# The attention loop of a fused FFN, attention, FFN kernel in a new order, with packed score banks and DMA transposes

**Trace summary.** One profiled execution on the slowest core, in us unless ns is written; L12 is line 12 of the kernel. 1 busy time (PEld: TensorE's weight loads), 2 busy tenths in 40 slices (PEclk: granted clock), 3 DMA queues, 4 the chain that ended last, 5 costly groups with the idle time before them and its releaser, 6 DMA issues. The chain is left out here.

```text
span 927.7 us, 25748 instructions
## 1 busy us (share of the span) xinstructions
PE 765.4 (82%) x7194; PEld 554.0 (60%) x7225; DVE 667.2 (72%) x2017; ACT 665.5 (72%) x1455; POOL 568.0 (61%) x672
## 2 busy tenths in 40 slices
PE   4889999106979999999999999999999776999980
PEld 4756777104645666666566666666566565667760
DVE  3858888455967777777777777777777357788873
ACT  2356777224879898989988998989899633667761
POOL 4357776232057776778677877678678625577751
PEclk9999999657999999999999999999999955899995
DMA  9111111433121223213231223213220080111115
GB/s 276 45 33 46 45 45 42 105 94 71 43 69 41 54 70 79 61 34 75 68 79 34 57 68 79 48 42 77 70 68 12 1 272 16 34 45 46 48 33 144
DMA packets 54463, 61.93 MB, mean 67 GB/s; under 512 B 8512, under 2 KB 34384, under 8 KB 54416
## 3 DMA queue, kind: packets, MB, share of 16 engines
q1 hardware_dynamic: 49424, 51.12, 21.4%
q0 software_dynamic: 4992, 10.23, 4.1%
HBM read 23.13 MB, written 8.26 MB: 34 GB/s over the span
## 5 line engine op out<-in xcount | busy, mean ns | idle before, releaser
L1061 POOL TENSOR_TENSOR at_Pl<-at_Pf,at_Ph 128x512 f16<-128x512 f32 (+3 forms) x384 | 344.9, 917 | 121.0 <-ACT at_Ph L1110 119.2
L1103 ACT ACTIVATE at_Pf<-at_bank,lnscale,at_unscale 128x512 f32<-128x512 f32 (+3 forms) x384 | 258.5, 673 | 47.1 <-PE at_bank L1213 26.8
L1110 ACT ACTIVATE at_Ph<-at_Pf 128x512 f16<-128x512 f32 (+3 forms) x384 | 196.7, 522 | 0.0
L1228 PE MATMUL at_bank<-at_V,at_Ph 128*128 (+1 forms) x1152 | 149.6, 193 | 12.7 <-POOL at_Pl L1061 10.3
L1357 DVE CUSTOM_DVE_ANT_0 at_mx_masked<-at_bank,maskrow 128x128 bf16<-128x128 f32 (+3 forms) x256 | 122.1, 487 | 40.4 <-PE at_bank L1190 39.4
L1230 PE MATMUL at_bank<-at_V,at_Ph 128*128 (+1 forms) x1152 | 145.7, 194 | 0.0
L1232 PE MATMUL at_bank<-at_V,at_Pl 128*128 (+1 forms) x1152 | 144.7, 195 | 0.0
L1205 PE MATMUL at_bank<-at_QQ,at_KK 128*128 128x512 f16 (+3 forms) x384 | 126.3, 329 | 14.7 <-ACT at_Pf L1103 14.4
L1228 PEld LDWEIGHTS at_bank<-at_V,at_Ph 128*128 128x128 f16 x1152 | 108.6, 98 | 47.5 <-POOL at_Pl L1061 25.2
L1209 PE MATMUL at_bank<-at_QM,at_KM 128*128 128x512 f16 (+3 forms) x384 | 125.4, 326 | 1.1 <-DVE at_QM L1391 1.1
L1230 PEld LDWEIGHTS at_bank<-at_V,at_Ph 128*128 128x128 f16 x1152 | 107.7, 97 | 18.4
(11 more groups left out here) (242 smaller groups left out, 1577.3 us busy)
## 6 DMA issues: line engine op xcount, KB each, us to landing
at_KK<-at_KH SPq DMA_DIRECT2D x64, 128.0 KB, 2.4
f_W<-in_L_ffn_W_dram SPq DMA_DIRECT2D x2, 2048.0 KB, 15.0
f_Yk<-y_rows SPq DMA_DIRECT2D x8, 512.0 KB, 6.0
at_QQ<-at_QH SPq DMA_DIRECT2D x32, 128.0 KB, 2.4
at_QQ<-at_QL SPq DMA_DIRECT2D x32, 128.0 KB, 2.4
at_QM<-at_QH SPq DMA_DIRECT2D x32, 128.0 KB, 2.3
at_KM<-at_KL SPq DMA_DIRECT2D x32, 128.0 KB, 2.4
xn_rows<-f_xn SPq DMA_DIRECT2D x4, 512.0 KB, 10.7
```

Of the source, the lines that this page charges most:

```text
L1061: pool.tensor_tensor(Pl[:, t % RP, 0:cols], Pf[:, t % RF, 0:cols], Ph[:, t % RP, 0:cols], ALU.subtract).then_inc(pl_done, 1)
L1103: act.activation(Pf[:, t % RF, 0:cols], ps_st[t % 2][:, o:o + cols], ACT.Exp, bias=c["lnscale"][:, 0:1], scale=unscale[:, 0:1]).then_inc(e ...
L1110: act.activation(Ph[:, (t - 1) % RP, 0:cols], Pf[:, (t - 1) % RF, 0:cols], ACT.Copy).then_inc(ph_done, 1)
L1228: pe.matmul(out, Ph[:, t % RP, b:b + P], V[:, bass.ds(at + HS, HS + 1)], start=first, stop=False, skip_group_check=True)
```

**Starting point.**

| | before |
|---|---|
| median of 3 runs | 929.33 us (927.65 to 929.81) |
| profiled execution: its time, its span | 929.5 us, 927.7 us |
| TensorE busy (matmuls) | 765.4 us, 82% |
| VectorE busy | 667.2 us, 72% |
| ScalarE busy | 665.5 us, 72% |
| GpSimd busy | 568.0 us, 61% |
| exponential to Pf, 384 instructions | 258.5 us |
| copy to Ph, 384 instructions | 196.7 us |
| low term to Pl, 384 instructions | 344.9 us |

**Computes.**

```python
x = x + 0.5 * _L0_ffn_ref(_layernorm(x), ...)
x = x + _L0_attn_ref(_layernorm(x), w_kv_down, w_kv_up, w_q, w_out)   # x: (2, 1024, 128) fp32
x = x + 0.5 * _L0_ffn_ref(_layernorm(x), ...)

def _L0_attn_ref(x, w_kv_down, w_kv_up, w_q, w_out):      # 16 heads of 64, rank 128
    kv = (x @ w_kv_down) @ w_kv_up
    k, v = kv[..., :1024], kv[..., 1024:]                 # each reshaped to (2, 1024, 16, 64)
    q = (x @ w_q).reshape(Bx, Tx, N_HEAD, HEAD_SIZE)
    att = jnp.einsum('bqhd,bkhd->bhqk', q, k) * HEAD_SIZE ** -0.5
    att = softmax(where(causal, att, -inf))
    y = jnp.einsum('bhqk,bkhd->bqhd', att, v).reshape(Bx, Tx, 1024)
    return y @ w_out
```

**Change tried.** The twelve score pieces of a head are put together in nine banks of 512 columns (128 with 384, and 256 with 256), so that the exponential, the copy and the low term are nine instructions of full width; the two score banks and the rings (Pf now three slots for four, Ph and Pl six) stay. Each engine gets a written-out order for a pair in place of one slot for each head. The high fp16 term of the result is made by ScalarE, the low one by GpSimd; SyncE turns both by four DMA transposes a pair, and the output product is three fp16 products for each block with w_out as two fp16 terms, in the bank (one for each half) that also takes the projections. Preparation takes the maximum of w_out too and splits it in two terms.

```diff
-CHUNKS = [(Q, j, max(j * P, Q * 512), (Q + 1) * 512 - max(j * P, Q * 512)) for Q in range(2) for j in range(4 * Q + 4)]
+CHUNKS = [[(0, 0, 0, 512, 0)],
+          [(0, 1, 128, 384, 0), (0, 3, 384, 128, 384)],
+          [(0, 2, 256, 256, 0), (1, 6, 768, 256, 256)],
+          [(1, 0, 512, 512, 0)],
+          [(1, 1, 512, 512, 0)],
+          [(1, 2, 512, 512, 0)],
+          [(1, 3, 512, 512, 0)],
+          [(1, 4, 512, 512, 0)],
+          [(1, 5, 640, 384, 0), (1, 7, 896, 128, 384)]]
 NC = len(CHUNKS)
+assert sorted((Q, j) for chunk in CHUNKS for Q, j, _, _, _ in chunk) == [(Q, j) for Q in range(2) for j in range(4 * Q + 4)]
+OPENS = ((0, 0), (1, 6))
+DONE_AT = (3, NC)
 MAXES = [(i, k0, min((i + 1) * P - k0, 512)) for i in range(QT) for k0 in range(0, (i + 1) * P, 512)]
-assert len(MAXES) == NC
-MAX_AT = [2, 2, 1, 2, 1, 2, 1, 1, 0, 0, 0, 0]
...
-LAG = 4
-RF = 4
+NM = len(MAXES)
+RS = 2
+RF = 3
 RP = 6
-assert NC % RF == 0 and NC % RP == 0 and LAG == 4
+FREE = 6
+assert 2 * NC % RS == 0 and NC % RF == 0 and 2 * NC % RP == 0 and NM % 2 == 0
...
-        wo = sb("wo", [P, NP, D])
+        wo_h = sb("wo_h", [P, NP, D], FP16)
+        wo_l = sb("wo_l", [P, NP, D], FP16)
...
-        ps_pr = banks[6]
         ps_shift = ps_mx[1][0:2 * QT, 0:P]
-        ps_yT = banks[7][:, :]
-        ps_proj = (ps_pr[:, :], ps_yT)
+        ps_misc = banks[6:8]
...
         y_own = sem("y_own")
...
+            def build_qq(sp, n, g):
+                sp.wait_ge(low_done, 4 * n + 2)
+                for s in range(2):
+                    own, other = halves_of(s)
+                    sp.dma_start(QQ[g][s][own, :], QH[own, :]).then_inc(qk_stack[s], 16)
+                    sp.dma_start(QQ[g][s][other, :], QL[own, :]).then_inc(qk_stack[s], 16)
+            def build_kk(sp, n, g):
+                sp.wait_ge(low_done, 4 * n + 4)
+                for s in range(2):
+                    own, other = halves_of(s)
+                    sp.dma_start(KK[g][s][own, :], KH[own, :]).then_inc(qk_stack[s], 16)
+                    sp.dma_start(KK[g][s][other, :], KH[own, :]).then_inc(qk_stack[s], 16)
...
+            def turn_y(sp, n, half):
+                sp.wait_ge(o_done, FREE + 2 * n + half - 1)
+                sp.nop(nofuse=True)
+                sp.wait_ge(y_done, 4 * n + 2 * half + 2)
+                sp.nop(nofuse=True)
+                for dst, src in ((yhT, yh), (ylT, yl)):
+                    sp.dma_start_transpose(dst[:, half, :, :], src[:, half, :, :].rearrange("p i d -> p (i d)")).then_inc(yT_done[half], 16)
+            def pair_sync(sp, n, g, first=False, last=False, more=True):
+                if not last:
+                    build_qq(sp, n + 1, 1 - g)
+                    build_kk(sp, n + 1, 1 - g)
+                    if more:
+                        load_weights(sp, n + 2)
+                if not first:
+                    turn_y(sp, n - 1, 0)
+                    turn_y(sp, n - 1, 1)
+                if not last:
+                    build_qm(sp, n + 1, 0)
+                    build_qm(sp, n + 1, 1)
             sp.wait_ge(wl_done, 4)
...
-        def slot_pool(pool, n, s, last=False):
-            for t, (Q, j, q0, cols) in enumerate(CHUNKS):
-                k = NC * (2 * n + s) + t
-                pool.wait_ge(ph_done, k + 1)
-                wait(pool, pv_ps, k - RP + 1)
-                pool.tensor_tensor(Pl[:, t % RP, 0:cols], Pf[:, t % RF, 0:cols], Ph[:, t % RP, 0:cols],
-                                   ALU.subtract).then_inc(pl_done, 1)
-                if t == SPLIT_MAX_AT and not last:
-                    split_max(pool, 2 * n + s + 1)
+        def low_of_P(pool, n, s, t):
+            k = NC * (2 * n + s) + t
+            pool.wait_ge(ph_done, k + 1)
+            wait(pool, pv_ps, k - RP + 1)
+            pool.tensor_tensor(Pl[:, (NC * s + t) % RP, :], Pf[:, t % RF, :], Ph[:, (NC * s + t) % RP, :],
+                               ALU.subtract).then_inc(pl_done, 1)
+        def low_of_y(pool, n, s, Q):
+            own = slice(s * HS, (s + 1) * HS)
+            pool.wait_ge(yh_done, 4 * n + 2 * Q + s + 1)
+            pool.tensor_tensor(yl[:, Q, :, own], yp[:, 4 * Q:4 * Q + 4, own], yh[:, Q, :, own],
+                               ALU.subtract).then_inc(y_done, 1)
+        def pair_gpsimd(pool, n, first=False, last=False):
+            low_of_P(pool, n, 0, 0)
+            low_of_P(pool, n, 0, 1)
+            low_of_P(pool, n, 0, 2)
+            low_of_P(pool, n, 0, 3)
+            split_max(pool, n, 1)
+            low_of_P(pool, n, 0, 4)
+            low_of_P(pool, n, 0, 5)
+            low_of_P(pool, n, 0, 6)
+            low_of_P(pool, n, 0, 7)
+            low_of_P(pool, n, 0, 8)
+            low_of_P(pool, n, 1, 0)
+            low_of_P(pool, n, 1, 1)
+            if not first:
+                low_of_y(pool, n - 1, 1, 1)
+            low_of_P(pool, n, 1, 2)
+            low_of_P(pool, n, 1, 3)
+            if not last:
+                split_max(pool, n + 1, 0)
+            low_of_P(pool, n, 1, 4)
+            low_of_P(pool, n, 1, 5)
+            low_of_P(pool, n, 1, 6)
+            low_of_P(pool, n, 1, 7)
+            low_of_y(pool, n, 0, 0)
+            low_of_y(pool, n, 1, 0)
+            low_of_P(pool, n, 1, 8)
+            low_of_y(pool, n, 0, 1)
         @block.gpsimd
         def _(pool):
...
             pool.wait_ge(scale_done, 1)
             pool.wait_ge(w_in, 80)
-            pool.tensor_scalar(wo[:, :, :], wo[:, :, :], vunscale[:, 0:1], None, ALU.mult).then_inc(wo_scaled, 1)
-            split_max(pool, 0)
-            for s in range(2):
-                slot_pool(pool, 0, s)
+            pool.tensor_scalar(wo, wo, woscale[:, 0:1], None, ALU.mult).then_inc(wo_scaled, 1)
+            pool.wait_ge(wo_scaled, 1)
...
+        def exponential(act, n, s, t):
+            k = NC * (2 * n + s) + t
+            act.wait_ge(st_ps, k + 1)
+            wait(act, pl_done, k - RF + 1)
+            act.activation(Pf[:, t % RF, :], ps_st[(s + t) % RS][:, :], ACT.Exp,
+                           bias=c["lnscale"][:, 0:1], scale=unscale[:, 0:1]).then_inc(exp_done, 1)
...
+        def high_of_y(act, n, s, Q):
+            own = slice(s * HS, (s + 1) * HS)
+            act.wait_ge(y_full, 4 * n + 2 * s + Q + 1)
+            if s == 0:
+                wait(act, yT_done[Q], 32 * n)
+            act.activation(yh[:, Q, :, own], yp[:, 4 * Q:4 * Q + 4, own], ACT.Copy).then_inc(yh_done, 1)
+        def pair_scalar(act, n, first=False, last=False):
+            exponential(act, n, 0, 0)
+            if not first:
+                high_of_P(act, n - 1, 1, 8)
+            if not last:
+                high_part(act, n + 1, 0)
+                high_part(act, n + 1, 1)
+            exponential(act, n, 0, 1)
+            high_of_P(act, n, 0, 0)
+            exponential(act, n, 0, 2)
+            high_of_P(act, n, 0, 1)
+            if not last:
+                high_part(act, n + 1, 2)
+            exponential(act, n, 0, 3)
+            high_of_P(act, n, 0, 2)
+            exponential(act, n, 0, 4)
+            high_of_P(act, n, 0, 3)
+            if not last:
+                high_part(act, n + 1, 3)
+            exponential(act, n, 0, 5)
+            high_of_P(act, n, 0, 4)
+            exponential(act, n, 0, 6)
+            high_of_P(act, n, 0, 5)
+            exponential(act, n, 0, 7)
+            high_of_P(act, n, 0, 6)
+            exponential(act, n, 0, 8)
...
-        def turn_y(pe, n, half):
-            pe.wait_ge(y_done, 4 * n + 3 + half)
-            if half == 1:
-                pe.wait_ge(low_done, min(4 * n + 12, 4 * NB) if isinstance(n, int) else 4 * n + 12)
-                pe.wait_ge(yT_done, 2 * n + 1)
-            else:
-                pe.wait_ge(low_done, min(4 * n + 8, 4 * NB) if isinstance(n, int) else 4 * n + 8)
+        def out_product(pe, n, half):
+            pe.wait_ge(yT_done[half], 32 * n + 32)
+            pe.wait_ge(low_done, min(4 * n + 11 + half, 4 * NB) if isinstance(n, int) else 4 * n + 11 + half)
+            hp = n % NP
+            wof_h = wo_h[:, :, :].rearrange("p h d -> p (h d)")
+            wof_l = wo_l[:, :, :].rearrange("p h d -> p (h d)")
             for i in range(4):
-                last = pe.transpose(ps_yT[:, i * P:(i + 1) * P], yp[:, 4 * half + i, :], c["ident"][:, :])
-            last.then_inc(yT_ps, 1)
-        def out_product(pe, n, half):
-            static = isinstance(n, int)
-            pe.wait_ge(yT_done, 2 * n + half + 1)
-            pe.wait_ge(low_done, min(4 * n + 12, 4 * NB) if static else 4 * n + 12)
-            if static or half == 1:
-                wait(pe, o_done, 2 * n + half)
-            hp = n % NP
-            wof = wo[:, :, :].rearrange("p h d -> p (h d)")
-            for i in range(4):
-                last = pe.matmul(ps_pr[:, i * P:(i + 1) * P], ypT[:, half, i * P:(i + 1) * P],
-                                 wof[:, bass.ts(hp, D)], start=True, stop=True)
+                out = ps_misc[half][:, i * P:(i + 1) * P]
```

(203 more changed lines are left out.)

240 lines of the change are left out of this document (104 added, 136 removed).

**Estimate beforehand.** TensorE's and ScalarE's load plus 2 to 3 us of waits was taken to set a pair's period; 1.6 us off it, 16 times, is 26 us, and preparation adds 1: 929 - 26 + 1 = 904 us, range 886 to 928.

**Outcome.** Run time went down by 4.4%.

| | before | after |
|---|---|---|
| median | 929.28 us (927.65 to 929.81, 4 runs) | 887.54 us (886.03 to 890.25, 4 runs) |
| ratio to before | | 0.9557 (95% interval 0.9531 to 0.9583) |
| span of the profiled execution | 927.7 us | 884.1 us |
| turn of the maxima, first and last start | 256.4 and 718.9 us | 255.9 and 669.6 us |
| one pair (that stretch through 15.5) | 29.84 us | 26.69 us |

The kernel is 41.7 us faster, forecast were 25. The loop gave back 15.5 times 3.15, or 49 us. Behind the last turn of the maxima the span goes on for 208.8 us before and 214.5 us after, which takes 6 us of that away again. The span so falls by 43.6 us in the profiled executions, the median by 41.7.

The account below looks back on a forecast made before the run.

Parts of the forecast that it names:

- TensorE's relief: Attention loop, a pair: y transposes (1.1 us) and fp32 output product (2.3) go, fp16 products add 1.6; 1.8 us saved.
- Work of ScalarE: Attention loop: fewer exponentials and copies save 3.3 us a pair, y copies add 1.7; with overlaps, 1.0 us saved.
- Work of TensorE and GpSimd: Attention loop, a pair: TensorE saves 1.8 us; GpSimd saves some 1 us, gains four 0.68 us subtractions, ends near 24.
- 2 to 3 us of waits: Attention loop: hand-over waits on top of TensorE's and ScalarE's load in a pair's period, which should follow that load down.
- the rival: Attention loop: four DMA transposes a pair, 8 us each, hold operand builds back; period near 32 us, 967 in all; slower 0.17.
- the preparation: Before the attention loop: one more maximum of the weights pays about 1 us back.

Follow-up runs that it names:

- packing alone: The kernel before with nine full score banks in a regular slot of nine steps, places scaled, result still turned on TensorE and multiplied in fp32: 1011.91 us.

**Why the prediction was right, and where it was mis-sized.**

Main cause: the written-out order, on nine even banks. With these alone, every engine still doing the work of the kernel before, the kernel took 896.6 us for 929, 32 of the 41.7 us gained. The full-width instructions bring 18.0 us more on top (896.6 to 878.6 us), and the new way of the result takes 8.9 us away (878.6 to 887.5 us). These are steps of one path from before to after, so they add up by construction; taken in another sequence the parts have other values, for the even banks with full-width instructions alone, in the regular order, made the kernel 82 us slower (1011.9 us).

**Direction and range.** Right: 904 us with a range from 886 to 928 was forecast, 887.5 us measured, at the low edge. The pair was to go from 29.6 to 28.0 us and went from 29.8 to 26.7. That the time still fell inside the range is in part luck: the largest part of the gain was in no term of the sum, and a part that was counted as a saving, TensorE's relief, came with a loss.

**Work of ScalarE: right.** The forecast took 1.0 us off a pair, from 777 ns at 512 columns and 461 at 128 (three fixed costs fewer of each kind a head), less the overlap of neighbours, plus four copies of the y terms. Measured: 26.93 to 25.65 us, 1.3 us. By its parts the forecast had 2.2 us off for packing and 1.3 us on for the copies, overlaps taken off; splitting the packed instructions again added 1.7 us to a pair's work, and removing the y copies took 0.9. Both parts were a little smaller than counted, and their errors nearly cancel.

**Work of TensorE and GpSimd: right in size, wrong in value.** TensorE was to lose 3.4 us of transposes and fp32 products a pair and get an estimated 1.6 us of fp16 products. The old instructions measure 3.4 us, and the twelve new products of a half run in 0.9 us, 1.7 us a pair. GpSimd was to end near 24 us a pair and is busy 23.8. TensorE's whole busy time fell by 2.2 us (27.7 to 25.5), but that isn't the relief alone: the order and banks alone, at the same work, took 0.9 of it, and the old way put back raised it by 0.7 only. The relief did not shorten the loop: with the old transposes and the fp32 product put back the kernel was 8.9 us faster. TensorE has 1.2 us of idle time a pair in the changed kernel, most of it the wait for the transposed data:

```profile
PE at_bank L1364 <- DMA at_ylT<-at_yl: 8.6, 10, 2.3
```

(the changed kernel, ten pairs), and the four copies sit on ScalarE, which has only 1.0 us of idle time a pair. Which of the two costs the 8.9 us was not separated. The Trainium skill, "DMA: Bandwidth & Descriptors", section "DMA Transpose (X-bar)", lists two-byte types as the only ones of a DMA transpose. By that rule the fp32 result has to become two fp16 terms first, which gives ScalarE and GpSimd the work; no run here tries a transpose in fp32. The trace shows the price, 406 ns for each copy and 674 ns for each subtraction.

**Waits: the step that failed.** The forecast held "2 to 3 us of waits" a pair as a constant on top of TensorE's and ScalarE's load, and let the period follow the load alone. The waits were what the order changes. ScalarE's idle time fell from 2.9 to 1.0 us a pair, and with the order and even banks alone from 2.9 to 0.9 us at nearly the same work (26.9 and 26.5 us). That is 1.9 to 2.0 us a pair, or some 30 us in 15.5 pairs, which the sum did not have. In the kernel before, exponentials of all widths waited for the last matmul of their bank, 23.8 us in nine pairs; in the changed one hardly any did. TensorE itself stood still 2.1 us a pair then, nearly all of it waits for exponentials, low terms and maxima (16.9 us in nine pairs), so ScalarE waited for TensorE at some moments and TensorE for ScalarE at others. These waits are read to mean that the scores came late for their place in TensorE's queue more than for lack of its time, and one kernel bears that out: with the order and even banks alone ScalarE's waits for TensorE are gone, and TensorE's are down to 5.1 us.

Nor does the period follow the load in any order. In the new one it does nearly (1.7 us more work on ScalarE, 1.5 us more a pair); in the regular order ScalarE had 2.5 us less work a pair and the pair got 5.1 us longer.

**The other side: the rival did not come, and the risk lay elsewhere.** Transposes of 8 us each would have held the operand builds back; they land after 2.4 to 2.5 us, and ScalarE waited 1.3 us in ten pairs for an operand build (2.2 us in the kernel without the transposes). The large loss was in the order itself. With nine banks in a regular slot of nine steps, places scaled by hand from twelve, the kernel took 1011.9 us with the old way of the result and 962.4 with the new one, though ScalarE had less work than before (24.5 and 25.9 us a pair against 26.9). TensorE stood still 6.1 and 5.1 us a pair, for the split of the maxima on GpSimd (23.1 and 31.2 us in 266) and, in the first, nearly as long for VectorE's copy of the turned result (22.4 us). Moving the maxima early in the slot gave back 7.4 us only, as new waits for VectorE took the place (20.4 us).

**Terms mis-sized or missing.** The forecast put 1 us on the preparation, for one more maximum of the weights; none of it shows, as the first turn of the maxima starts at 255.9 us for 256.4. And behind the last turn of the maxima the changed kernel takes 6 us longer (208.8 to 214.5 us), for which the forecast had no term. The transposes are not the reason: with the old way of the result put back, and so without them, it is 213.6 us, and with the order and even banks alone 214.4. These kernels share their end. VectorE's last additions to X (L1378, L1505), and the last division of a result (L1371, L1493), in the kernel before:

```profile
735.82 0.69 DVE L1378 TENSOR_TENSOR X<-at_bank,X 128x512 f32<-128x512 f32 x1 [1.25 <-PE at_bank L1257]
...
736.64 0.42 DVE L1371 TENSOR_TENSOR at_yp<-at_bank,at_rden 128x256 f32<-128x256 f32 x1
...
739.96 0.69 DVE L1378 TENSOR_TENSOR X<-at_bank,X 128x512 f32<-128x512 f32 x1 [1.46 <-PE at_bank L1257]
```

and with the old way of the result in the new order:

```profile
681.33 0.42 DVE L1493 TENSOR_TENSOR at_yp<-at_bank,at_rden 128x256 f32<-128x256 f32 x1
...
684.88 0.75 DVE L1505 SCALAR_TENSOR_TENSOR X<-at_bank,at_ounscale,X 128x512 f32<-128x512 f32 x1 [2.17 <-PE at_bank L1318]
...
688.60 0.75 DVE L1505 SCALAR_TENSOR_TENSOR X<-at_bank,at_ounscale,X 128x512 f32<-128x512 f32 x1 [2.17 <-PE at_bank L1318]
```

Before, the first half of the last pair was added ahead of the last division; in the new order both halves come behind it, one after the other. From the start of the last division to that of the last addition it is 3.3 us in the kernel before, 7.3 us with the old way put back and 7.0 us in the changed kernel. The granted clock bears on it too. With the old way put back it is 0.50 from 681 to 689 us, the lower level of 1.2 GHz, after TensorE had waited for the last low terms; in the kernel before it is 1.00 until 739 us. The eight matmuls of an output product take 2.08 us at the one and 1.16 us at the other. How much is the order of the end and how much the clock was not separated, and some 3 us lie ahead of the last division and were not traced to a cause.

**Open.** Which placement inside the new order is worth most isn't known: one regular order at nine steps was tried, in two forms, and a better one may exist. Nor was the order tried on the twelve uneven banks, so that order and even banks count as one part here; even banks in the regular order lost, but only with full-width instructions.

**What to carry to other kernels.**

Idle time of an engine that is 90% busy is a term with a cause of its own: list what each wait is for before calling it overhead, since a new order, with even banks, for the same work was worth more here (32 us) than the instructions saved (18 us). When the number of steps in a software pipeline changes, the places of all side work (maxima, projections, copies) have to be found anew; scaling them cost 33 and 82 us over the kernel before. Moving work off a busy engine pays only if the engines that take it over, and the wait for its return, are off the limit: here TensorE's relief of 1.7 us a pair went with a loss of 8.9 us in all.

**What the runs showed of the hardware.**

- Neighbouring activations overlap: the durations of ScalarE's 52 instructions of a pair sum to 31.4 us in the kernel before, in which it is busy 26.8 us. Packed into 36 exponentials and copies a pair in place of 48, its busy time fell by 2.5 us in the kernel with packing alone, where the single durations promise 3.3.
- A DMA transpose of a 128x512 fp16 tile within SBUF is as quick to land (2.4 us) as a plain 64-row copy in the same loop (2.3 us), but SyncE's instruction that issues it takes 1.2 us, against some 0.5 us for the copy.
- The granted clock fell where TensorE stood still. With packing alone, where it was idle 6.1 us of a pair of 34.9, it executed nothing from 400 to 402 us and had 0.51 from 402 to 404, about the lower level (1.2 GHz); by 406 to 408 it was 1.00 again. The mean from 320 to 586 us is 0.93 there, 0.97 with 5.1 us of idle time a pair, and 0.99 to 1.00 in the kernels with 4.2 us or less. What the clock adds to the 82 us of loss was not separated from the waits.
